# Identity products of a recurrent main loop: four 128x32 blocks in place of one whole-array product

## What was changed

`keep_clock` issues, in place of one product with the 128x128 identity as weights, four products whose weights are 32 columns of it each. Each writes its own 32 partitions of the same PSUM columns; the columns that run through the array are as many per block as they were for the whole. The other users of `fill` (preparation and start of the pipeline) stay as they were.

```diff
             def keep_clock(t, n):
 
-                fill(z_bank[(t // BLK + 1) % 2], 1, 1 + n, False)
+                z = z_bank[(t // BLK + 1) % 2]
+                for j in range(QUAD):
+                    r = slice(32 * j, 32 * j + 32)
+                    t_.matmul(z[r, P:P * (1 + n)].rearrange("p (a n) -> p a n", a=n), ident_bf[:, r],
+                              ident_bf[:].rearrange("p (a n) -> p a n", a=1).broadcast_to([P, n, P]),
+                              start=False, stop=False, skip_group_check=True)
```

## The computation

```python
def reference(x, cond_1024, ...):                       # x: 2 x 1024 x 256, float32
    x = x + _L0_cond_ref(x, cond_1024[:, None, :], ...) # 16-head attention, then a 256-1024-256 MLP
    x = x + _L1_cond_ref(x, cond_1024, Wx, Wh, b)
    return x

def _L1_cond_ref(x, h0, Wx, Wh, b):
    xW = jnp.einsum('ntd,dh->nth', x, Wx) + b
    def step(prev_h, xw_t):
        next_h = jnp.tanh(xw_t + prev_h @ Wh)
        return (next_h, next_h)
    _, hs = jax.lax.scan(step, h0, jnp.swapaxes(xW, 0, 1))   # 1024 steps, each needs the one before
    return jnp.swapaxes(hs, 0, 1)
```

## Where the time went without the edit

| | before |
|---|---|
| time, median of 3 runs | 1364.1 us |
| time of the profiled execution | 1361.28 us |
| its span | 1359.5 us |
| TensorE matmul busy | 1195.9 us (88%) |
| VectorE / ScalarE / GpSimd busy | 637.4 / 658.5 / 394.5 us |
| granted TensorE clock, mean | 0.976 |
| step: transpose on VectorE (L1006), mean of 1024 | 265 ns |
| step: tanh on ScalarE (L713), mean of 1024 | 175 ns |
| whole-array identity products from 400 to 1300 us | 237 of 128 columns, 124 of 384, 11 of 256 |
| their mean durations | 230, 331 and 283 ns |

### Its profile

The page is one execution under the profiler, slowest core; times in us unless marked ns, Lnnn a source line. Parts: engine busy times, 40 slices in busy tenths (PEclk is TensorE's granted clock), DMA queues, the critical chain, the costliest instruction groups (busy, mean ns, idle before and its releaser), DMA issues.

```text
span 1359.5 us, 76644 instructions
## 1 busy us (share of the span) xinstructions
PE 1195.9 (88%) x34963; PEld 763.5 (56%) x34963; DVE 637.4 (47%) x2405; ACT 658.5 (48%) x2178; POOL 394.5 (29%) x1345
## 2 busy tenths in 40 slices
PE   2688688899999999999999999999999999988887
PEld 0344366565656565656565656565656566644433
DVE  3599912244444444444545454545454545444322
ACT  0355466555555555545454545555555555532211
POOL 2645402332323232323232323232323232323200
PEclk9888899799999999999999999999999999999999
DMA  9000000000000000000000000000000000000000
GB/s 252 1 1 0 1 6 4 2 12 8 12 10 11 9 10 10 10 10 11 10 11 9 11 10 11 10 11 10 11 10 10 11 10 10 10 10 8 5 8 6
DMA packets 15895, 19.75 MB, mean 15 GB/s; under 512 B 3538, under 2 KB 14930, under 8 KB 15571
## 3 DMA queue, kind: packets, MB, share of 16 engines
q1 hardware_dynamic: 13680, 12.07, 3.2%
q10 hardware_dynamic: 1890, 2.79, 0.8%
HBM read 10.66 MB, written 2.10 MB: 9 GB/s over the span
## 4 chain that ended last, share of the span: by engine, by line
PE 49%; DVE 25%; ACT 13%; issue 7%; POOL 4%; DMA 1%; SPq 0%; DVEq 0%; ACTq 0%; POOLq 0%
PE bank L1221 23%; DVE bank L1006 10%; ACT hist L713 6%; PE bank L1129 6%; PE bank L1142 5%; PE bank L1152 5%; ACT xp_buf L632 4%; PE bank L1075 4%; PE bank L1063 3%; POOL scal L377 2%; DMA xp_buf<-in_x_dram 1%; PE bank L1069 1%; DVE work L1015 1%; DVE nw L822 1%; DVE qf L846 1%
## 5 line engine op out<-in xcount | busy, mean ns | idle before, releaser
L1006 DVE STREAM_TRANSPOSE bank<-bank 128x64 f32<-128x64 f32 x1024 | 271.4, 265 | 570.8 <-PE bank L1221 562.8
L1221 PE MATMUL bank<-wh,hist 128*16 128x64 f32 x16384 | 427.7, 222 | 73.9 <-ACT hist L713 46.4
L713 ACT ACTIVATE hist<-bank 128x4 f32<-128x4 f32 x1024 | 178.8, 175 | 543.4 <-DVE bank L1006 535.6
L1221 PEld LDWEIGHTS bank<-wh,hist 128*16 128x16 f32 x16384 | 254.7, 96 | 292.5 <-ACT hist L713 256.5
L632 ACT ACTIVATE xp_buf<-bank 128x512 f32<-128x512 f32 x512 | 302.1, 594 | 14.8 <-PE bank L1129 13.1
L1142 PE MATMUL bank<-xp_buf,vals 128*17 128x64 f32 x8192 | 233.3, 223 | 1.1 <-issue 0.7
L1129 PE MATMUL bank<-qT,kT 96*128 96x64 bf16 x4096 | 210.5, 195 | 16.7 <-ACT xp_buf L632 7.8
L1129 PEld LDWEIGHTS bank<-qT,kT 96*128 96x128 bf16 x4096 | 157.4, 99 | 61.5 <-ACT xp_buf L632 33.6
L1075 PE MATMUL bank<-ident_bf 128*128 128x128 bf16 (+3 forms) x705 | 179.4, 309 | 2.5 <-DVE mod L785 2.5
L1152 PE MATMUL bank<-wf,work 128*32 128x256 f32 x2048 | 160.1, 386 | 3.3 <-ACT work L675 3.3
L1142 PEld LDWEIGHTS bank<-xp_buf,vals 128*17 128x17 f32 x8192 | 139.2, 98 | 27.9 <-issue 3.3
(11 more groups left out here) (193 smaller groups left out, 1130.9 us busy)
## 6 DMA issues: line engine op xcount, KB each, us to landing
xp_buf<-in_x_dram SPq DMA_DIRECT2D x4, 512.0 KB, 13.8
wf<-in_L_cond_w_f_dram SPq DMA_DIRECT2D x2, 1024.0 KB, 13.3
work<-in_x_dram SPq DMA_DIRECT2D x32, 64.0 KB, 2.3
work<-work SPq DMA_DIRECT2D x16, 128.0 KB, 2.0
out_dram<-work SPq DMA_DIRECT2D x64, 32.0 KB, 1.6
qf<-in_L_cond_w_ada_dram ACTq DMA_DIRECT2D x2, 768.0 KB
bf<-in_L_cond_b_f_dram ACTq DMA_DIRECT2D x1, 512.0 KB, 12.8
work<-in_L_cond_w_q_dram SPq DMA_DIRECT2D x1, 256.0 KB, 16.9
```

Of the source, the lines that this page charges most:

```text
L713: a.activation(hist[:, :, ROWS * (t + 1):ROWS * (t + 1) + B], z[:, 64:128].rearrange("p (c r) -> p c r", c=2)[:, :, B * m:B * m + B], ACT. ...
L1006: v.transpose(z[:, 64:128], z[:, 0:64]).then_inc(s["tr_v"], 1)
L1221: mm = t_.matmul(z[32 * j:32 * j + ROWS, 0:64], hist[:, c, base:base + ROWS], wh[:, c, 64 * j:64 * j + 64], start=False, stop=(c == 1 and ...
```

## On the chip

About level: a run takes 0.43% more time than it did.

The kernel after takes 1371.1 us, the median of 20 runs (1361.25 to 1373.92), against 1364.12 us for 20 runs of the kernel before (1360.63 to 1368.33): a ratio of 1.0043, 95% interval 1.0028 to 1.0057. It became slower by about 0.4%. The profiled executions are 1361.28 us before and 1367.43 us after, with spans of 1359.5 and 1365.7 us; the difference of 6.2 us between the two spans is what the profile has to explain.

What follows compares the result with a forecast made beforehand. The recurrence (products, transpose, tanh, next products) was taken to bound the main loop. Of the TensorE time freed, 372 x 0.015, about 6 us, was to be gained: 1358 us against 1364.12 before, range 1342 to 1372.

Steps and rivals of the forecast that it cites:

- four blocks side by side in about 0.1 us: TensorE behind a step: four blocks expected to overlap like the step's 16 narrow products, which take 0.42 us together.
- some 0.15 us freed in each of 372 slots: 400 to 1300 us: TensorE time freed per slot, as a whole-array product costs about 0.27 us and four blocks about 0.1.
- the way to the other side: Last 80 us: shorter blocks let the clock halve, some 70 steps lose time, about 1380 us; chance of slower overall 0.18.
- The gain that was forecast: 400 to 1300 us: 372 slots each give back 0.015 us, about 6 us in all.
- The prediction's own two steps: The step at 700.64 us without an identity product behind it and the next with a whole-array one: 1.01 us each.
- a third of an average excess over all slots: 400 to 1300 us: steps average 1.056 us against 1.01; each slot with an identity product returns a third of 0.046 us.
- Its price of 0.3 us per step: Last 80 us: if the clock halves, some 70 steps lose about 0.3 us each.

## Looking back

### Why the prediction was wrong

The forecast was 1358 us, about 6 us faster; the kernel became 7 us slower (1371.1 against 1364.12 us, ratio 1.0043).

**The cause of the outcome.** The change issues four weight loads and four products where one of each stood, and TensorE's instructions are brought in by DMA in blocks of 256. A tile has 64 slots with a step of the recurrence in each; in slots 1 to 26, where attention is issued between the steps, TensorE already took 67.5 instructions per us. Where one hole followed another after the change, a block of 256 took mostly 4.02 or 3.75 us, 64 to 68 per us: the stream was about as dense as its supply. With 4% more instructions in those slots (1908 for 1830 per tile) TensorE stood still more often at block boundaries: holes of over 0.2 us there grew from 6.1 to 22.5 us in tiles 1 to 13, and those tiles from 877.7 to 889.1 us. At other places of the stream the same count gives about 2 us both before and after. The two halves of the change were run apart. Whole-array products cut in four, the instruction count alone, took 1368.84 us against 1360.94 us (ratio 1.0074, 1.0049 to 1.0100). One block in place of four, the shape alone, took 1360.04 us (0.9973 to 1.0010). Eight products per slot took 1390.23 us in one run. With the four blocks kept only outside the dense slots the kernel took 1359.71 us (0.9964 to 1.0003). The added instructions in dense slots are thus enough for a loss, and without them there is none; why whole-array products cut in four had holes of 14.6 us, and the change with as many instructions 22.5 us, stays open. The Trainium skill, Runtime: NRT & Kernel Launch, section Instruction fetch mechanics, says that instructions are refilled in 16 KiB blocks of 256 and that crossing a block is mostly hidden. The trace agrees on the block (285 packets of 16 KB for two times 36466 instructions); on the hiding the measurement decides, and here 49 of the 222 crossings in tiles 1 to 13 had a hole.

**The step that failed.** The prediction summed the cost of the added work as time on the array alone: four blocks side by side in about 0.1 us, so some 0.15 us freed in each of 372 slots, and 6 us of it won. The time on the array was about right: next work started 0.29 us behind the step, not 0.50. That TensorE needs instructions as well as array time was not in the sum, neither as a term nor as the way to the other side: it was put at nothing, and it cost 11.4 us in tiles 1 to 13 of the profiled execution. The page before had the instruction queue with 273 packets, 4.47 MB, and 76,644 instructions on all engines; how near the supply was to its end, it did not say.

**The gain that was forecast** was put in the wrong place. In tiles 1 to 13 the freed time turned into idle time before a step that waits for tanh, as the prediction said of most of it: with one block per slot TensorE waited there for tanh 29.0 us in all, before 23.2. No part was given back that the runs can show (these tiles took 878.7 us with one block, before 877.7). The prediction's own two steps, 1.01 us each with and without an identity product, spoke for that. Where it did come is tile 14, with two wide products per slot ahead of an MLP's pieces: 68.8 us before, 66.6 after, 66.5 with one block or with the blocks only in thin slots. The forecast took a third of an average excess over all slots, where it should have asked which slots wait for TensorE. It also took 372 products for 372 slots; they stand in 321, since tile 14 has two in most.

**The way to the other side**, a lower clock at the end, did not come: the granted clock was 1.00 from 275 to 1350 us before and after, and 1.00 from 1280 to 1350 us even with one block of four. The 0.98 that the prediction read as the level of the last 80 us before is an average: 1.00 to 1350 us and 0.82 in the last 10 us, where the steps end (the last starts at 1354.5 us). Its price of 0.3 us per step stands on no row, and no run shows it.

**What scatters.** The start before the first step took 273.7 to 278.1 us with unchanged code. A difference of a few us between two profiles is not read from their spans, but from the same stretch in both.

### What to carry to other kernels

A product cut into smaller ones is paid for twice: in array time, where blocks side by side cost little, and in instructions, two for each piece. Where a long unrolled program issues many small products, count instructions per microsecond in its densest stretch before adding any; in this kernel stretches of some 26 us at 67 to 69 per us had holes at the block boundaries, the more of them the more instructions were added, though the densest 27 us of a run reached 71 per us before and 74 with eight products per slot; a stretch at 63 per us took the added instructions free of charge. Idle time that the profile puts down to "issue", in the middle of a group without waits and at changing lines, is worth holding against the instruction queue of the DMA.

### What the runs showed of the hardware

- TensorE's instruction refill: one 16 KB packet per 256 instructions. Where one hole followed another, at neighbouring block boundaries, they ended 3.4 to 4.4 us apart after the change, mostly 3.75 or 4.02; a hole of over 0.3 us ended 2.9 us (median of 38, after the change) behind the start of the last packet ahead of it, and the next packet started 1.1 us later. What takes the 2.9 us, of which the packet's own time is 1.1 us, no run shows.
- Holes have no fixed slot: as the block boundary drifts through the program from tile to tile, other slots are hit, and a tile may go nearly free (67.4 us for tile 12 after, with one hole; 69.6 for tile 9, with seven).
- A whole-array product of 128 columns among narrow ones cost 0.21 us of TensorE more than four blocks (next work 0.50 us behind the step, 0.29 with blocks), nearly as much as leaving it out would save (0.23 us behind the step without one, in the trace before).
- The granted clock stayed at 1.00 from 1280 to 1350 us with a quarter of the identity products' array work.
